# A graph attention kernel: three of the mask additions of each chunk go from TensorE to VectorE

## The diff under test

In steps 10, 16 and 18 of each chunk TensorE no longer adds the mask; VectorE adds it to the `exps` slot, as GpSimd does in its steps, but in its own order two steps later (ahead of the work of the slots of steps 12, 18 and 20). The Exp of those pairs waits for it. The slot behind each add takes no maxima, and the 32 products of each chunk are spread over the slots that are left. The semaphores of the Prelu are merged into one, and an unused path, in which VectorE did a Prelu, is gone.

```diff
-    VE_STEPS = ()
+    VE_STEPS = ((10, 16, 18), (10, 16, 18), (10, 16, 18))
+    VE_BEHIND = 2
...
+            busy |= {SLOTS * i + (u + VE_BEHIND) // 2 * 3 + (u + VE_BEHIND) % 2 + 1
+                     for i in range(max(first, 0) // SLOTS, last // SLOTS + 1) for u in VE_STEPS[i % CPG]}
             return [at for at in range(max(first, 0), last) if at not in busy]
...
+                if 2 * mt in VE_STEPS[k % CPG] or 2 * mt + 1 in VE_STEPS[k % CPG]:
+                    act.wait_ge(mask_added_ve, ve_adds(k, 2 * mt + 1))
                 act.activation(both, both, ACT.Exp, scale=SCALE).then_inc(probs_ready, 1)
...
+            def add_mask(k, u):
+                g, mt, n = STEPS * k + u, u // 2, width(k)
+                m = slice(0, rows_of(mt))
+                ve.wait_ge(mask_turned[k % 2], 16 * CT * (k // 2 + 1))
+                ve.wait_ge(*leaky_of(g))
+                ve.tensor_tensor(exps[m, g % EXPS, :, 0:n], exps[m, g % EXPS, :, 0:n],
+                                 mask_t[m, k % 2, mt, 0:n].rearrange("m (a n) -> m a n", a=1).to_broadcast(
+                                     [rows_of(mt), 2, n]), ALU.add).then_inc(mask_added_ve, 1)
...
-                    if slot % 3 < 2 and slot // 3 * 2 + slot % 3 in VE_STEPS:
-                        leaky(k, slot // 3 * 2 + slot % 3)
+                    if slot % 3 < 2 and slot // 3 * 2 + slot % 3 - VE_BEHIND in VE_STEPS[k % CPG]:
+                        add_mask(k, slot // 3 * 2 + slot % 3 - VE_BEHIND)
...
-                        if u not in POOL_STEPS:
+                        if u not in POOL_STEPS + VE_STEPS[c]:
                             pe.matmul(into, eye_b[0:rows, 0:rows], mask_t[0:rows, k % 2, mt, 0:n],
                                       start=True, stop=False, skip_group_check=True)
                         last = pe.matmul(into, k_stack[:, p, h, m0:m0 + rows], q_stack[:, p, h, n0:n0 + n],
-                                         start=u in POOL_STEPS, stop=True, skip_group_check=True)
+                                         start=u in POOL_STEPS + VE_STEPS[c], stop=True, skip_group_check=True)
```

More of the change, by code:

```diff
@@ L130, in graph_attention_resnorm @@
         scores_full = sem("scores_full")
-        leaky_by_act = sem("leaky_by_act")
-        leaky_by_ve = sem("leaky_by_ve")
+        leaky_done = sem("leaky_done")
+        mask_added_ve = sem("mask_added_ve")
         probs_ready = sem("probs_ready")
@@ L234, in pool_adds, with ve_adds @@
             return len(POOL_STEPS) * k + sum(at <= u for at in POOL_STEPS)
+        def ve_adds(k, u):
+            return (sum(len(VE_STEPS[i % CPG]) for i in range(k)) + sum(at <= u for at in VE_STEPS[k % CPG])
+                    if k >= 0 else 0)
         def leaky_of(g):
-            by_ve = len(VE_STEPS) * (g // STEPS) + sum(at <= g % STEPS for at in VE_STEPS)
-            return (leaky_by_ve, by_ve) if g % STEPS in VE_STEPS else (leaky_by_act, g + 1 - by_ve)
+            return leaky_done, g + 1
         parts = (part1, part2, part3)
@@ L337, in _ @@
                         sp.wait_ge(mask_added, pool_adds(k - 1, STEPS))
+                        sp.wait_ge(mask_added_ve, ve_adds(k - 1, STEPS))
                     for t in range(CT):
@@ L580, in _ @@
                     g, m = STEPS * k + u, slice(0, rows_of(u // 2))
[L581 to L587, removed]
+                    act.wait_ge(scores_full, g + 1)
+                    if g >= EXPS:
+                        act.wait_ge(attended_done, g // 2 - EXPS // 2 + 1)
+                    act.activation(exps[m, g % EXPS, :, 0:width(k)], scores[m, g % 2, :, 0:width(k)],
+                                   ACT.Prelu, alpha=SLOPE).then_inc(leaky_done, 1)
                     if u % 2 == 1:
```

## What the kernel has to compute

```python
feats  = einsum('bnf,hfo->bhno', x, kernel)
scores = einsum('hbnd,hbdm->hbnm', x @ w_self, x @ w_other)
masked = leaky(a * scores, 0.2) / 4 + where(a == 0, -1e9, 0)
attn   = softmax(masked, -1) * where(a == 0, 0, 1)
y      = relu(einsum('bhnm,bhmo->bhno', attn, feats) + bias)
out    = layernorm(x + y.reshape(8, 1500, 64))
```

## The kernel as it stood

| | before |
|---|---|
| median of 3 runs | 1215.17 us (1214.96 to 1216.49) |
| profiled execution | 1215.1 us, its span 1213.4 us |
| TensorE busy | 1068.9 us (88%) |
| ScalarE busy | 1065.0 us (88%) |
| GpSimd busy | 808.9 us (67%) |
| VectorE busy | 807.4 us (67%) |
| chain that ended last, by engine | PE 45%, DVE 18%, issue 15%, ACT 10%, POOL 10% |

### Its profile

How to read it: one execution, slowest core, us unless ns; L and a number is a source line. 1 busy time by engine, 2 the same in 40 slices (tenths; PEclk the granted TensorE clock), 3 DMA queues, 4 the chain that set the end, 5 groups by cost and what they waited for, 6 DMA issues and landing times.

```text
span 1213.4 us, 17299 instructions
## 1 busy us (share of the span) xinstructions
PE 1068.9 (88%) x5824; PEld 350.7 (29%) x5824; DVE 807.4 (67%) x1876; ACT 1065.0 (88%) x914; POOL 808.9 (67%) x702
## 2 busy tenths in 40 slices
PE   3688998989989899898999899898998989999974
PEld 2222333223323233223332233222332333332211
DVE  4767687666677676775876668767667757777501
ACT  2178999989989799898998899998998989999995
POOL 4373675955867748666768667596586775776565
PEclk9989999989999899999999999999999999999998
DMA  6692641636625455436445274163653453631200
GB/s 181 180 270 56 177 109 50 161 76 181 151 46 141 91 146 155 112 89 133 121 124 158 60 198 112 47 164 74 180 152 52 139 100 121 156 58 28 41 5 13
DMA packets 216744, 139.83 MB, mean 115 GB/s; under 512 B 197360, under 2 KB 198512, under 8 KB 216656
## 3 DMA queue, kind: packets, MB, share of 16 engines
q1 hardware_dynamic: 214112, 137.44, 45.2%
q10 hardware_dynamic: 2544, 1.29, 0.5%
HBM read 78.28 MB, written 3.07 MB: 67 GB/s over the span
## 4 chain that ended last, share of the span: by engine, by line
PE 45%; DVE 18%; issue 15%; ACT 10%; POOL 10%; ACTq 2%; DMA 1%; DVEq 0%; POOLq 0%
PE turn L801 14%; PE attended L828 11%; DVE masked_out L622 11%; PE scores L903 10%; ACT exps L586 7%; PE scores L901 6%; POOL exps L410 5%; DVE masked_out L631 2%; ACT exps L534 2%; POOL mask L403 2%; POOL normed L472 1%; ACTq L249 1%; DVE masked_out L609 1%; PE turn L769 1%; PE turn L761 1%
## 5 line engine op out<-in xcount | busy, mean ns | idle before, releaser
L410 POOL TENSOR_TENSOR exps<-exps,mask_t 128x1024 f32<-128x1024 f32 (+3 forms) x216 | 451.2, 2089 | 322.1 <-ACT exps L586 316.2
L586 ACT ACTIVATE exps<-scores 128x1024 f32<-128x1024 f32 (+3 forms) x576 | 560.8, 1024 | 87.7 <-PE scores L903 85.6
L622 DVE CUSTOM_DVE_ANT_0 masked_out<-turn,mask 128x1024 bf16<-128x1024 f32 (+1 forms) x368 | 449.6, 1222 | 166.0 <-PE turn L801 154.0
L534 ACT ACTIVATE exps<-exps 128x2048 f32<-128x2048 f32 (+3 forms) x288 | 546.1, 1897 | 3.7 <-POOL exps L410 1.0
L903 PE MATMUL scores<-q_stack,k_stack 108*128 108x512 bf16 (+3 forms) x1152 | 402.3, 380 | 38.5 <-issue 23.8
L801 PE MATMUL turn<-k_stack,q_stack 96*128 96x512 bf16 (+1 forms) x1128 | 367.4, 387 | 55.4 <-DVE halves L622 29.3
L828 PE MATMUL attended<-exps,values 128*32 128x512 f32 (+3 forms) x2304 | 303.3, 599 | 2.9 <-ACT exps L534 2.9
L631 DVE CUSTOM_DVE_ANT_0 masked_out<-turn,mask 128x476 bf16<-128x476 f32 (+1 forms) x368 | 238.7, 649 | 82.7 <-PE turn L801 79.7
L901 PE MATMUL scores<-mask_t,eye_b 128*128 128x512 bf16 (+1 forms) x720 | 274.1, 381 | 6.3 <-ACT exps L586 5.5
L801 PEld LDWEIGHTS turn<-k_stack,q_stack 96*128 96x128 bf16 (+1 forms) x1128 | 92.3, 100 | 364.8 <-DVE halves L622 153.9
L903 PEld LDWEIGHTS scores<-q_stack,k_stack 108*128 108x128 bf16 (+1 forms) x1152 | 110.1, 101 | 182.3 <-issue 47.5
(11 more groups left out here) (82 smaller groups left out, 380.5 us busy)
## 6 DMA issues: line engine op xcount, KB each, us to landing
adj_in<-in_adj_dram SPq DMA_DIRECT2D x88, 750.0 KB, 5.8
q_stack<-part SPq DMA_DIRECT2D x192, 46.9 KB, 2.1
k_stack<-part SPq DMA_DIRECT2D x168, 46.9 KB, 2.1
adj_in<-in_adj_dram SPq DMA_DIRECT2D x8, 468.8 KB
x_in<-in_x_dram SPq DMA_DIRECT2D x8, 352.0 KB
residual<-in_x_dram SPq DMA_DIRECT2D x16, 128.0 KB
out_dram<-normed SPq DMA_DIRECT2D x16, 128.0 KB
mask_t<-mask SPq DMA_TRANSPOSE x96, 4.2
```

The lines of the kernel that those rows point to most:

```text
L410: gp.tensor_tensor(exps[m, g % EXPS, :, 0:n], exps[m, g % EXPS, :, 0:n], mask_t[m, k % 2, mt, 0:n].rearrange("m (a n) -> m a n", a=1).to_b ...
L534: act.activation(both, both, ACT.Exp, scale=SCALE).then_inc(probs_ready, 1)
L586: act.activation(exps[m, g % EXPS, :, 0:width(k)], scores[m, g % 2, :, 0:width(k)], ACT.Prelu, alpha=SLOPE).then_inc(leaky_by_act, 1)
L622: ve.tensor_tensor_reduce(out=masked_out[n, 0, 0:2 * CHUNK], in0=wide[n, :, :].rearrange("n b m -> n (b m)"), in1=mask[n, k % 2, t, 0:2 * ...
```

## On the chip

Slower: a run takes 6.3% more time than it did.

| | before | after |
|---|---|---|
| median | 1215.4 us (1214.96 to 1216.49, 4 runs) | 1292.48 us (1291.52 to 1293.21, 4 runs) |
| span of the profiled run | 1213.4 us | 1290.6 us |
| TensorE busy | 1068.9 us | 1065.6 us |
| ScalarE busy | 1065.0 us | 1077.3 us |
| VectorE busy | 807.4 us | 926.7 us |

The kernel became 6.3% slower: the ratio is 1.0632, 95% interval 1.0614 to 1.0651, 77 us.

The account below looks back on a forecast made before the run. The prediction took ScalarE to pace the kernel where the change acts: 1215.2 us, minus 14 us of its waits returned, plus 7 us for VectorE's adds, gives 1208 us, range 1194 to 1230.

Parts of the forecast that it names:

- ScalarE paces the kernel: Where the change acts, Prelu and Exp run back to back; ScalarE idles mostly before Prelu, awaiting TensorE's scores, 85.6 us.
- Most of the 144 mask products are off the path, 14 us come back: TensorE is only two score slots ahead; ScalarE's waits return about 1.7 us for each of eight graphs, 14 us.
- the two waits of ScalarE that were to go: In the graph read, 1.06 us at the value products behind step 10 and 0.67 us ending a third chunk.
- An add takes at least 1.22 us and 2 to 3 us when it meets GpSimd: VectorE's 72 adds: at least 88 us from a maximum's 1.222 us; 2 to 3 us each while GpSimd works.
- Exp still has some 2 us in hand: VectorE's adds come two steps late but before the pair's Exp, which still has some 2 us in hand.
- 0.1 us for each add, 7 us in all: Added time on the path from VectorE's 72 adds sometimes holding an Exp, the maxima and TensorE: 7 us.
- The way to slower: The lock makes 72 adds late for Exp by 0.4 us, 29 us; half of 14 us returns: 1237 us; slower 0.35.
- The 3.83 us seam between chunks stays: ScalarE's 3.83 us wait at a seam lies ahead of any changed step, so it stays.

## Looking back

### Why the prediction was wrong

The forecast was 1208 us, between 1194 and 1230, and faster; measured were 1292.48 us, 6.3% slower.

The main cause is one meeting in each chunk. VectorE's add of step 18 starts while GpSimd adds the mask of step 20, stands still until GpSimd is done, and ScalarE's Exp and TensorE's next maximum wait behind it. With GpSimd made to wait until that add was done, and nothing else changed, the kernel took 1240.87 us: 51.6 of the 77 us came back. With the add of step 18 put back on TensorE, and the other two kept, it took 1226.99 us: 13.9 us less again, close to the 14.2 us that Exp still waits for this add when it meets nobody. The forecast had put 7 us for all of this, behind a step that said that Exp has time in hand.

Step by step:

- *ScalarE paces the kernel, so what counts is what it waits for.* That held. The 77 us are found on ScalarE almost to the end: 41.4 us of Exp waiting for the new adds, 22.6 us more of Prelu waiting for scores, 12.3 us more busy time.
- *Most of the 144 mask products are off the path, 14 us come back.* The first half held, the 14 us did not come: the two waits of ScalarE that were to go grew, from 1.06 to 1.21 us behind step 10 (in five of six chunks, 1.88 us in the sixth) and from 0.67 to 1.18 us at the end of the third chunks. At the first of them TensorE stood in front of the products that make the next graph's values because VectorE's wide maximum was not done, not because it was slow itself: it had its scores out and waited 0.56 us for that maximum. In the kernel after, it waits 0.99 or 1.00 us at all six such places, longer by about the time of the two mask products that are gone there, which start 0.22 us apart. The rows before and after (L769 and L777 are those products, L622 and L631 the wide maximum, and the last row is the Prelu that waits behind them in the kernel after):

```profile
712.84 1.55 PE L769 MATMUL turn<-w_values,x_t 64*128 64x64 f32 x24 [0.56 <-DVE halves L622]
...
292.09 1.56 PE L777 MATMUL turn<-w_values,x_t 64*128 64x64 f32 x24 [0.99 <-DVE halves L631]
...
294.66 1.02 ACT L595 ACTIVATE exps<-scores 128x1024 f32<-128x1024 f32 x1 [1.21 <-PE scores L911]
```

With the maxima in their new slots but all mask products kept, TensorE waited 0.56 us there and ScalarE 1.20 or 1.21 us, the same as without the products: fewer products ahead of such a wait only make it longer. The growth of ScalarE's wait from 1.06 us is that of the new slots. The forecast did not look at who ended the wait of the engine that ended the wait.
- *An add takes at least 1.22 us and 2 to 3 us when it meets GpSimd.* That held: 1.22 us alone in 128x1024, 2.66 or 2.67 us in step 18 of the wide chunks, 1.99 to 2.00 in most of the narrower ones. In the forecast it was read from one operation of 16 elements that took 1.26 us and ended with GpSimd's. The Trainium skill, "SBUF — State Buffer", sections "Who interferes with whom" and "Summary: rules for kernel authors", states it as a rule: an instruction of VectorE with two SBUF inputs contends with a GpSimd instruction that reads SBUF, and the one that comes second is fully blocked. The trace agrees: the 14 held adds of step 18 in wide chunks all end 1.08 to 1.09 us after the operation of GpSimd that they met (728.19 after 727.10), the seven in narrower chunks 1.01 us after it.
- *Exp still has some 2 us in hand.* This step failed. For the add of step 18 there is nothing in hand. VectorE comes to it late, behind the narrow maximum that the add of step 16 holds back and behind the statistics: even when GpSimd is kept away, Exp waits for that add 0.86 us in a wide chunk, 14.2 us in all. The adds of steps 10 and 16 made no Exp wait, in this kernel or without that of step 18, though six adds of step 10 lasted 3.12 or 3.13 us beside GpSimd: they had time in hand.
- *0.1 us for each add, 7 us in all.* This is the term that was mis-sized most: with nothing of the 14 us returned, the adds cost the whole 77 us. The mean hid a fixed meeting: the adds of step 16 lasted 1.20 us on average and were never held by GpSimd, those of step 18 lasted 2.30 us on average and were held in 21 of 24 chunks, because GpSimd's add of step 20 is released just when VectorE gets round to step 18. What an add so held costs is more than its own delay: 23.9 us less in the adds (124.1 to 100.2 us) gave back 51.6 us.
- *Left out of the sum: TensorE's clock.* In the chunk read, TensorE was busy 1.29 of 4.00 us while the held add kept VectorE from the narrow maximum, and then ran 7 us at 0.54 of full speed, eight products with the values taking 1.93 us in place of 1.06. In the kernel before, such a stretch stood behind a long seam (0.57 over 692 to 696 us, after TensorE was busy 0.31 of 4.00 us). With the meeting taken away the granted clock at the same place was 1.00, and over the run 0.985 in place of 0.956. That is one place where the wait for scores grew; its share by itself was not measured.
- *The way to slower was this lock, with 1237 us.* The kind was right, and its size far too small: Exp late by 0.4 us for each of 72 adds, 29 us, where it was late by 1.05 to 2.61 us for 21 of them, 41.4 us, and with what stood behind them.
- *The 3.83 us seam between chunks stays.* It did not: at the same seam of the kernel after the wait is 1.20 us, and over all seams the idle time ahead of the first two Prelus fell from 35.5 to 10.0 us, with GpSimd waiting to 5.1. ScalarE comes later to the seam, so some 25 to 30 us of the loss were hidden by a wait that was there already; this is read from the traces and was not tested apart. It is also why Prelu's wait for scores with GpSimd waiting, 86.5 us, looks like the 85.6 us of before: ahead of all other Prelus the idle time is 85.1 us, where it was 52.2.

What the other parts cost was small. The maxima in fewer slots, with no add on VectorE, took 1216.12 us, the time of before. The adds of steps 10 and 16 without that of step 18 cost 0.8%: in that run TensorE's shift products waited 23.1 us for the narrow maximum that stands behind the add of step 16, where before only their weight loads had waited for it, 8.6 us. The add of step 16 matters more beside that of step 18: without it, 26.8 of the 77 us came back, 10.9 of them in Exp's waits: in seven chunks the add of step 18 then came just early enough to hold GpSimd's add instead, which took about 3.23 us, and Exp waited 0.51 us in place of 2.33. Taken one after the other the parts are 51.6 us for the meeting, 13.9 for the rest of the add of step 18 and 11.6 for the other two adds; in another order they would be others, since each of them moves the add of step 18. That the remaining 25 us of the kernel in which GpSimd waits are 14.2 us of Exp's waits and 8.6 us more busy time of ScalarE is read from its page and was not taken apart further.

### What to carry to other kernels

Before work with two SBUF operands goes to VectorE, look up in the timeline what GpSimd does at that very moment of the loop, not how busy it is on average: a meeting that comes once in each turn holds VectorE for the full remaining length of GpSimd's operation, and costs that and whatever waits behind VectorE where the next engine has no time in hand. The adds of step 10 met GpSimd too, for up to 3.13 us, and no Exp waited for them. If GpSimd has time to spare, let it wait for VectorE; here one wait on a semaphore was worth 51.6 us. Taking work from an engine helps only if that engine ends the wait itself; where it stands waiting for another, the time goes into that wait.

### What the runs showed of the hardware

VectorE's blocked add shows as a longer busy time, not as a wait: 2.67 us in place of 1.22, and 3.13 us in step 10 of first chunks, where it met a subtraction of GpSimd of 3.12 us. So VectorE's busy time went up by 119 us for 72 adds whose work is 72 times 1.2 us, about 86 us, and the view of what the adds waited for names ScalarE alone. The rows of the kernel after:

```profile
703.04 3.12 POOL L431 TENSOR_TENSOR part<-rest,part 128x1536 bf16<-128x1536 f32 x1
...
704.11 3.13 DVE L702 TENSOR_TENSOR exps<-exps,mask_t 128x1024 f32<-128x1024 f32 x1
```

GpSimd ends at 706.16 and VectorE at 707.24, 1.08 us later, close to the 1.22 us of an add alone: by this the add's work starts only when GpSimd is done, or just before. The maxima, which take one operand from PSUM, show nothing of the kind: their mean was 1.222 us before and 1.223 us after, with GpSimd busy two thirds of the time.
